# Ranking graph edges by row block: three bins counted in one fp32 word, bases added as 16-bit halves

**Profiler page.** One profiled execution on the slowest core, in us unless ns is written; L12 is line 12 of the kernel. 1 busy time (PEld: TensorE's weight loads), 2 busy tenths in 40 slices (PEclk: granted clock), 3 DMA queues, 4 the chain that ended last, 5 costly groups with the idle time before them and its releaser, 6 DMA issues.

```text
span 4361.8 us, 84188 instructions
## 1 busy us (share of the span) xinstructions
PE 3109.2 (71%) x20541; PEld 2680.3 (61%) x20542; DVE 3371.1 (77%) x10606; ACT 1532.9 (35%) x4535; POOL 2805.6 (64%) x2771
## 2 busy tenths in 40 slices
PE   5959957994898499766455655556666664688888
PEld 4949957884888499665455555555555553354544
DVE  7979998999899899886677777777666666465665
ACT  5938915880795299200000000000000004454543
POOL 0067666667666767677577777777777774775640
PEclk9979988997999799998788888888888887798999
DMA  0011111111111111142432212212212123599983
GB/s 10 0 31 47 44 41 36 42 40 40 40 43 43 35 39 44 47 116 53 112 95 52 53 52 53 53 52 53 53 52 53 53 53 90 52 120 117 129 130 145
DMA packets 150478, 263.20 MB, mean 60 GB/s; under 512 B 48559, under 2 KB 101086, under 8 KB 145086
## 3 DMA queue, kind: packets, MB, share of 16 engines
q0 software_dynamic: 88000, 180.40, 22.6%
q1 hardware_dynamic: 32290, 64.70, 3.9%
q10 hardware_dynamic: 29916, 14.86, 1.2%
HBM read 195.73 MB, written 64.05 MB: 60 GB/s over the span
## 4 chain that ended last, share of the span: by engine, by line
POOL 28%; DVE 25%; issue 19%; PE 16%; DMA 8%; DVEq 4%; POOLq 0%; ACT 0%; ACTq 0%; SPq 0%
POOL arena L523 24%; DVE arena L752 7%; DMA scores<-arena 6%; PE ps_app L1085 5%; POOL arena L539 4%; DVE arena L720 4%; DVE arena L590 3%; DVE arena L675 3%; PE ps_val L1047 3%; PE ps_rank L1021 2%; PE ps_idx L1044 2%; DVE arena L682 2%; PE ps_app L1129 2%; DVEq L720 1%; DVEq L726 1%
## 5 line engine op out<-in xcount | busy, mean ns | idle before, releaser
L1085 PE MATMUL ps_app<-arena 128*128 x11520 | 1651.6, 305 | 829.8 <-SPq L434 369.4
L1085 PEld LDWEIGHTS ps_app<-arena 128*128 128x128 f32 x11520 | 1542.4, 216 | 935.9 <-issue 933.2
L523 POOL DMA_INDIRECT arena<-in_emb,arena x1175 | 1291.2, 1099 | 808.1 <-issue 346.2
L752 DVE TENSOR_TENSOR arena<-arena,ps_app 128x256 f32 x2880 | 1190.9, 414 | 495.4 <-PE ps_app L1085 474.2
L523 POOL DMA_INDIRECT arena<-h_rows,arena x1175 | 1117.2, 951 | 393.0 <-issue 389.9
L720 DVE TENSOR_SCALAR arena<-iota_r,arena 128x256 f32<-128x256 f32 x2880 | 1200.2, 418 | 117.9 <-issue 107.8
L1232 ACT ACTIVATE arena<-arena 125x128 bf16<-125x128 bf16 x3360 | 1061.9, 572 | 132.7 <-DVE arena L673 132.3
L1276 ACT ACTIVATE arena<-arena 128x128 f32 x70 | 20.6, 295 | 1865.7 <-ACTq L1269 1864.2
L1047 PE MATMUL ps_val<-arena 125*128 125x288 bf16 x3600 | 640.8, 287 | 0.0
L539 POOL DMA_INDIRECT arena<-combined_rows,idx x400 | 387.9, 970 | 212.2 <-issue 115.2
L1044 PE MATMUL ps_idx<-arena 125*128 125x288 bf16 x2400 | 495.5, 288 | 19.7 <-ACT arena L1232 19.3
(11 more groups left out here) (196 smaller groups left out, 2233.9 us busy)
## 6 DMA issues: line engine op xcount, KB each, us to landing
scores<-arena SPq DMA_DIRECT2D x32, 1280.0 KB, 21.1
arena<-in_emb,arena POOLq DMA_INDIRECT x1175
arena<-h_rows,arena POOLq DMA_INDIRECT x1175
scores<-arena SPq DMA_DIRECT2D x8, 1130.5 KB, 23.1
arena<-combined_rows,idx POOLq DMA_INDIRECT x400, 14.6
h_rows<-arena SPq DMA_DIRECT2D x1, 6272.0 KB, 23.6
combined_rows<-arena SPq DMA_DIRECT2D x7, 896.0 KB, 8.7
arena<-in_emb ACTq DMA_DIRECT2D x6, 896.0 KB
```

The source lines that it names most:

```text
L523: pool.indirect_dma_start(out=gath[:, at:at + D], out_offset=None, in_=table[:, :], in_offset=bass.IndirectOffsetOnAxis(ap=idx_s[:, TG0[k] ...
L752: ins = dve.tensor_tensor(part, part, ps_app[n][:, u, :], ALU.add)
L1085: ins = pe.matmul(ps_app[b][:, u, r * P:r * P + P], hot[:, b, u, r * P:r * P + P], gath[:, bass.ds(offs[u], D)], start=True, stop=True)
```

**Starting point.**

| what | us |
|---|---|
| median of three runs | 4361.36 (4354.12 to 4364.51) |
| the profiled execution's own time | 4363.56 |
| its span | 4361.8 |
| VectorE busy | 3371.1 (77%) |
| TensorE products busy | 3109.2 (71%) |
| GpSimd busy | 2805.6 (64%) |
| ScalarE busy | 1532.9 (35%) |

**Computes.**

```python
N = emb.shape[0]                       # 12501
h = emb; acc = emb
for _ in range(LAYERS):                # 2
    h = jax.ops.segment_sum(adj_val[:, None] * h[adj_col], adj_row, num_segments=N)
    acc = acc + h
graph_item_embs = acc / (LAYERS + 1)
combined = graph_item_embs[items] + item_features[items]
...
scores = select @ _l2norm(graph_item_embs).T
```

**Modification.** Bins g, g+17 and g+34 share one one-hot (of 17). An edge's entry is weighted by 1, 256 or 65536 by which third its bin is in, so that one fp32 running count holds three 8-bit counts; it is made in three lots of 6, 6 and 5 groups. TensorE adds these over groups, and each edge takes its own byte. The bases of bins (51 now, with two empty) are kept as pairs of 16-bit values in one 32-bit word; ScalarE copies word x one-hot, TensorE adds the halves in bf16, into one bank for each third, and VectorE selects among the three banks. The tables of rows and ring places are 16 bits wide. In the merged loop the 51 base steps are spread over the last 14 turns rather than seven in each of the last seven; TensorE loads the ring places of two turns at once.

```diff
+DG = 3
+GB = -(-NB // DG)
+NBP = DG * GB
+LOTS = [(0, 6), (6, 12), (12, 17)]
+PB = GB
+SPREAD = 14
...
-        tab = sb("tab", [1, TPAD], I32)
-        tab_s = sb("tab_s", [1, TPAD], I32)
+        tab = sb("tab", [1, TPAD], U16)
+        tab_s = sb("tab_s", [1, TPAD], U16)
...
+            first = QUADS[k] - SPREAD
+            for q in range(rounds * TURN, QUADS[k]):
+                if k + 2 < K and q >= first:
+                    if q == first:
+                        rank_first(k + 2)
+                    for g in range(NBP * (q - first) // SPREAD, NBP * (q - first + 1) // SPREAD):
+                        rank_group(k + 2, g)
+                apply_turn(k, 0, q)
...
-            groups = NB // BG
-            for q in range(rounds * TURN, QUADS[k]):
-                if k + 2 < K and q >= QUADS[k] - groups:
-                    if q == QUADS[k] - groups:
-                        rank_first(k + 2)
-                    rank_group(k + 2, q - QUADS[k] + groups)
-                apply_turn(k, 0, q)
...
+                dve.tensor_scalar(upper1[e, 0:c], t0[e, 0:c], float(GB), None, ALU.is_ge)
+                link(dve.tensor_scalar(upper2[e, 0:c], t0[e, 0:c], float(2 * GB), None, ALU.is_ge))
+                dve.tensor_scalar(weight[e, 0:c], upper1[e, 0:c], 255.0, 1.0, ALU.mult, ALU.add)
...
-                for b in range(NB):
-                    ins = dve.tensor_scalar(oh2[:, b, :], binb[e, 0:c], iota_r[e, b:b + 1], None, ALU.is_equal)
+                for g in range(GB):
+                    ins = dve.tensor_scalar(oh2[:, g, :], word[e, 0:c], float(g), None, ALU.is_equal)
...
-                link(dve.tensor_tensor_scan(seen[e, 0:NB * c], ones_f[e, 0:1].to_broadcast([EP, NB * c]),
-                                            oh[e, 0:NB * c], 0.0, ALU.mult, ALU.add))
+                for i, (a, b) in enumerate(LOTS):
+                    w = (b - a) * c
+                    mine = seen[e, i % 2, 0:w]
...
+                    link(dve.tensor_tensor(ohw2, oh2[:, a:b, :],
+                                           weight[e, 0:c].unsqueeze(1).to_broadcast([EP, b - a, c]), ALU.mult))
+                    if i > 1:
+                        dve.wait_ge(s_count, k * len(LOTS) + i - 1)
+                    link(dve.tensor_tensor_scan(mine, ones_f[e, 0:1].to_broadcast([EP, w]), ohw[e, 0:w], 0.0,
+                                                ALU.mult, ALU.add))
+                    link(dve.tensor_copy(tiles_f[e, a:b].unsqueeze(2), mine2[:, :, c - 1:c]))
+                    dve.tensor_tensor(mine, mine, oh[e, a * c:b * c], ALU.mult).then_inc(s_pick, 1)
...
+                link(dve.tensor_scalar(base_h[e, :, 1], tiles_i[e, :], 128.0, None, ALU.add))
+                dve.tensor_copy(base_h[e, :, 0], base_i[e, :]).then_inc(s_base, 1)
+                dve.wait_ge(s_count, (k + 1) * len(LOTS))
+                link(dve.tensor_copy(pk[e, 0:c], ps_count[e, 0:c]))
+                link(dve.tensor_tensor(pk[e, 0:c], pk[e, 0:c], byte[e, 0:c], ALU.bitwise_and))
+                dve.tensor_tensor(r1[e, 0:c], pk[e, 0:c], unit[e, 0:c], ALU.mult)
...
-                link(dve.tensor_copy(pk[e, 0:c], ps_rank[0][e, 0:c]))
+                link(dve.tensor_copy(mine, first))
+                link(dve.copy_predicated(mine, upper1[e, 0:c].bitcast(I16).unsqueeze(2).to_broadcast(halves), second))
+                link(dve.copy_predicated(mine, upper2[e, 0:c].bitcast(I16).unsqueeze(2).to_broadcast(halves), third))
...
-                for b in range(NB):
-                    if b % BG == 0:
-                        pe.wait_ge(s_pick, k * (NB // BG) + b // BG + 1)
-                    pe.matmul(dst, ident_b[e, e], seen2[:, b, :], start=False, stop=False, skip_group_check=True)
+                for i, (a, b) in enumerate(LOTS):
+                    pe.wait_ge(s_pick, k * len(LOTS) + i + 1)
+                    for g in range(a, b):
+                        ins = pe.matmul(ps_count[e, 0:c], ident[e, e], seen[e, i % 2, (g - a) * c:(g - a + 1) * c],
+                                        start=g == 0, stop=g == GB - 1, skip_group_check=True)
+                    ins.then_inc(s_count, 1)
...
-                for u in range(BG):
-                    pe.wait_ge(s_based, k * NB + g * BG + u + 1)
-                    pe.matmul(ps_rank[0][e, 0:c], ident[e, e], picked[e, u, 0:c], start=False, stop=False,
-                              skip_group_check=True).then_inc(s_pickf, 1)
+                c, e, g = CHUNKS[k], slice(0, EP), n % GB
+                pe.wait_ge(s_based, k * NBP + n + 1)
+                pe.matmul(ps_base[n // GB][e, 0:2 * c], ident_b[e, e], picked_b[e, g, 0:2 * c], start=g == 0,
+                          stop=g == GB - 1, skip_group_check=True).then_inc(s_pickf, 1)
...
-                pe.load(slots[b], tab_s[0:1, bass.ds(i * W + (TILE0[k] + h * W), W)])
-                offs = [pe.snap(r, min_val=0, max_val=(GR * W - 1) * D) for r in slots[b]]
+                if b == 0:
+                    pe.load(slots[h // 2 % 2], tab_s[0:1, bass.ds(i * W + (TILE0[k] + h * W), 2 * W)])
+                offs = [pe.snap(r, min_val=0, max_val=(GR * W - 1) * D)
+                        for r in slots[h // 2 % 2][b * W:b * W + W]]
...
-                    for u in range(BG):
-                        act.wait_ge(s_pickf, k * NB + i * BG + u + 1)
-                        b = bass.ds(i * BG + u, 1)
-                        act.activation(picked[e, u, 0:c], oh2[:, b, :].rearrange("p a c -> p (a c)"), ACT.Copy,
-                                       scale=base[e, b]).then_inc(s_based, 1)
-                loop(act, NB // BG, pick_bases)
+                    for u in range(PB):
+                        act.wait_ge(s_pickf, k * NBP + i * PB + u + 1)
+                        act.activation(picked[e, u, 0:c], oh2[:, u, :], ACT.Copy,
+                                       scale=base_w[e, bass.ds(i * PB + u, 1)]).then_inc(s_based, 1)
+                loop(act, DG, pick_bases)
```

More of the change, by code:

```diff
@@ L21 @@
 I32 = mybir.dt.int32
+I16 = mybir.dt.int16
 U16 = mybir.dt.uint16
@@ L35 @@
 FULL, LAST = N // P, N % P
-BG = 7
+DG = 3
+GB = -(-NB // DG)
+NBP = DG * GB
+LOTS = [(0, 6), (6, 12), (12, 17)]
+GP = max(b - a for a, b in LOTS)
+PB = GB
 CHUNKS = [240] * 5
-assert sum(CHUNKS) == EC and NB % BG == 0
+assert sum(CHUNKS) == EC and max(CHUNKS) < 256 and LOTS[-1][1] == GB
 W = 4
@@ L100, in sem @@
             return ctx.enter_context(nc.semaphore(name))
-        WORDS = 46176
+        WORDS = 45624
         arena = sb("arena", [P, WORDS], F32)
@@ L134, in build @@
         vb = view(CMAX // 2, [CMAX], BF16)
-        oh = view(CMAX * NB // 2, [NB * CMAX], BF16)
+        oh = view(CMAX * GB // 2, [GB * CMAX], BF16)
+        word, upper1, upper2, weight = (view(CMAX // 2, [CMAX], BF16) for _ in range(4))
+        unit = view(CMAX, [CMAX], F32)
+        byte = view(CMAX, [CMAX], I32)
         cnt_at = top[0]
-        seen = view(CMAX * NB // 2, [NB * CMAX], F16, at=cnt_at)
-        picked = view(BG * CMAX, [BG, CMAX], F32, at=cnt_at + CMAX * NB // 2)
+        seen = view(2 * GP * CMAX, [2, GP * CMAX], F32, at=cnt_at)
+        ohw = view(CMAX * GP // 2, [GP * CMAX], BF16, at=cnt_at + 2 * GP * CMAX)
+        pick_at = cnt_at + 2 * GP * CMAX + GP * CMAX // 2
+        picked = view(PB * CMAX, [PB, CMAX], F32, at=pick_at)
+        picked_b = view(PB * CMAX, [PB, 2 * CMAX], BF16, at=pick_at)
         oht = view(PR * PW * CAPMAX // 2, [PR, PW, CAPMAX], BF16)
@@ L148, in build @@
         word_at, part_at = cnt_at, cnt_at + CAPMAX
-        top[0] = max(top[0], cnt_at + CMAX * NB // 2 + BG * CMAX)
+        based = view(2 * CMAX, [2 * CMAX], F32, at=cnt_at + 4 * CAPMAX)
+        assert 4 * CAPMAX + 2 * CMAX <= 2 * GP * CMAX
+        top[0] = max(top[0], pick_at + PB * CMAX)
         kept_at, kept = low + ACCW, (2 * ST + 2) * L
@@ L187, in build @@
         assert max(top[0], layers) <= WORDS
[L190 to L195, removed]
+        tiles_i = sb("tiles_i", [P, NBP], I32)
+        tiles_f = sb("tiles_f", [P, NBP], F32)
+        tiles_inc = sb("tiles_inc", [P, NBP], F32)
+        base = sb("base", [P, NBP], F32)
+        upto = sb("upto", [P, NBP], F32)
+        hist = sb("hist", [P, NBP], F32)
+        base_i = sb("base_i", [P, NBP], I32)
+        base_h = sb("base_h", [P, NBP, 2], BF16)
+        base_w = base_h[:].rearrange("p a h -> p (a h)").bitcast(F32)
         past = sb("past", [P, QT, NB - 1], F32)
@@ L230, in build @@
         ps_rank = [bank("ps_rank0"), bank("ps_rank1")]
+        ps_count, ps_base = ps_rank[1][:, 2 * NBP:2 * NBP + CMAX], [ps_rank[0], ps_idx, ps_val]
         ps_app = [ctx.enter_context(nc.psum_tensor(f"ps_app{n}", [P, W, R], F32)) for n in range(2)]
@@ L242, in build @@
         s_pick = sem("ranks_picked")
+        s_count = sem("ranks_summed")
+        s_ranked = sem("ranks_read")
         s_base = sem("bin_bases_made")
@@ L388, in merged @@
         def merged(eng, k, apply_turn, perm_turn, finish, rank_first, rank_group, rank_rest):
```

(141 more changed lines are left out.)

**Forecast.** VectorE was taken to pace the first pass, with TensorE setting the tail of later rankings and GpSimd's gathers the time from the last chunk on. Gains of 2 x 12 + 3 x 19 = 81 us gave 4280 us, range 4250 to 4318.

**After the run.** The edit cost 2.5% of the run time.

The changed kernel takes 4470.61 us (median of four runs, 4468.54 to 4475.85), the kernel before 4359.38 us beside it: the ratio is 1.0254, 95% interval 1.0239 to 1.027. It is 2.5% slower. The profiled execution took 4475.85 us, its span is 4474.1 us.

The account below looks back on a forecast made before the run.

Parts of the forecast that it names:

- fewer one-hots and scanned elements: In the first ranking VectorE keeps 17 of 49 one-hots and 4080 of 11760 scanned elements: 6.2 and 16.1 us less.
- 12 forecast: In each ranking of the first pass, VectorE gets to the bases of bins about 12 us earlier.
- the added operations: In each ranking, some 25 small vector operations and three products by the weights add an estimated 8 to 10 us.
- Chunks 0 and 1: First two chunks of the first pass: earlier bases, unblocked ScalarE picks and a longer rank read gain about 12 us each.
- Chunks 2, 3 and 4: Later rankings: picks spread over 14 turns keep TensorE below VectorE's 2.7 us a turn, gaining about 19 us each.
- The last chunk: From the last chunk on, GpSimd's gathers set the time, 228 in 286 us, and merely start earlier.
- the sum: Over the five chunks of the first pass, 2 x 12 + 3 x 19 = 81 us gained.
- the halving of TensorE's table loads: From the last chunk on, halving these loads changes little, so nothing was counted for it.
- The forecast rival: First pass: gathers can't keep up, shorter rankings become ring waits, added operations stay: 4360 us; chance of slower 0.04.

**Why the prediction was wrong.**

The prediction was 4280 us and faster; measured were 4470.61 us, 2.5% slower. The main cause is the 16-bit tables, which the prediction gave no price at all. VectorE's load of eight table values into registers takes 1.83 us at 16 bits and took 0.60 us at 32 bits, and it stands in VectorE's queue between additions that set the pace of the first pass. With both tables at 32 bits and all else of the change kept, the kernel took 4262.13 us, 2.2% faster than the kernel before, inside the predicted range of 4250 to 4318 us; with only the table of rows narrowed in the kernel before, it took 4530.67 us, where that kernel took 4370.53 us beside it.

Point by point:

- The ranking leaves fewer one-hots and scanned elements (6.2 and 16.1 us less): right. In the first ranking the one-hots went from 9.48 to 2.33 us, and the three scans take 3.16 + 3.16 + 2.66 = 8.98 us against 24.66 us. ScalarE's first pick starts at 43.92 us, before at 54.29 us, so VectorE was 10 us earlier, for 12 forecast: of the 22.8 us saved, the added operations took back some 12 us, where 8 to 10 were estimated.
- Chunks 0 and 1, ranked with no turns beside them, gain about 12 us each: right. The first loop in which edges are moved starts 25.4 us earlier (315.1 to 289.7 us).
- Chunks 2, 3 and 4 gain about 19 us each, as TensorE no longer exceeds VectorE's 2.7 us in seven turns: the mechanism is right, but its gain did not show. A turn in this ranking has four base sums of 0.82 us and 1.80 us of products at full clock, 2.6 us, where it had 4.63 us. Yet the first of the three stretches with such a ranking, from one loop to the next, went only from 145.7 to 142.1 us (the others from 146 to 144 and from 144 to 144 us), since twelve loads of 1.23 us more, 15 us, and TensorE's longer loads lie in it. With both tables at 32 bits it is 123.0 us, a gain of 22.7 us.
- The last chunk is set by GpSimd's gathers and merely starts earlier: nearly right with 32-bit tables (344.0 us before, 348.0 us after), wrong with narrow ones. It took 367.5 us, because VectorE's turns with their longer loads became slower than the gathers: TensorE's products waited 54.8 us for gathered rows before and 15.1 us after, and for VectorE's one-hots 48.4 us before and 81.7 us after (1776 to 2108 and 1861 to 2216 us).
- Register loads have no term in the sum: this is the step that failed. The prediction named only the halving of TensorE's table loads, from the last chunk on, and counted nothing for it; on the narrower tables and on VectorE's loads it was silent. TensorE's loads did halve in number, but each went from 0.332 to 1.921 us; VectorE's, as many as before, became three times as long. The four loops in which edges are moved took about 285 instead of 256 us each, 1141 instead of 1025 us together, 116 us more: more than the whole gain of the ranking.
- The forecast rival, that the gathers could not keep up with shorter rankings, did not happen: with both tables at 32 bits the first pass ended 92 us earlier, for 81 us forecast.

The costs of the two tables do not add up. Widening the table of rows alone brought the ratio to the kernel before from 1.0254 to 0.9953, widening the table of ring places alone to 1.0185, widening both to 0.9781. Both engines take part in each turn, and the slower sets the pace: VectorE's loads hold the loop at 285 us whichever width TensorE's table has; with VectorE's table wide, TensorE's loads hold it at 267 us; with both wide it is 256 us.

In the second pass the longer loads hardly show (1488 us before, 1490 us after), though VectorE's queue was held there as well: its idle time before the one-hots grew from 65.6 to 295.3 us. Before the change TensorE's products waited 309 us there for gathered rows, after it 106 us, so the loads took up time that had been spent waiting.

The price could have been read before the change. The kernel before already read one 16-bit table: TensorE's load of eight such values took 1.926 us, beside VectorE's 0.598 us for eight 32-bit values. Those rows stand in the queues' own entries and not among the busy engines, since register loads aren't counted as busy; on an engine they show only as idle time ended by "issue".

The Trainium skill, in "Runtime: NRT & Kernel Launch", section "Instruction fetch mechanics", gives about 200 ns for each register, even in bulk, for the register loads that the page describes, which are not loads from a kernel's own table on the chip. The 16-bit loads here come near that figure (1.828 us / 8 = 0.23 us), the 32-bit loads don't (0.598 us / 8 = 0.075 us); for these tables the measurement decides.

What stays open: why the narrow load is slow, and whether a load of 32-bit values of the same length would cost the same. With the load written three times in a row, the trace still held 360 loads, so that this wasn't tested. That each narrow load holds VectorE's queue is shown by the idle time before the next one-hots (39.6 us in a loop, before 8.9 us).

**What to carry to other kernels.**

Price every register load on the engine that sets the pace, and by the width of its table: a change of a table's type that saves memory can be a change of the time in that engine's queue. Here it cost time only where that engine set the pace: the first pass lost 116 us in its four loops, the second pass under 3 us. When a line's idle time is ended by "issue", look up the queue's own instructions there; and look in the kernel at hand for a load of the type that the change would use, since its row is the price. When two engines share a turn, undo a suspected cost on both before its size is believed.

**What the runs showed of the hardware that was not expected.**

- Eight 16-bit values took about three times as long to load into registers as eight 32-bit ones: eight took 1.83 us (VectorE) and 1.92 us (TensorE) at 16 bits, 0.598 and 0.591 us at 32 bits; four 32-bit values on TensorE took 0.332 us. Why is not shown.
- A whole kernel can lose 160 us (4370.53 to 4530.67 us) by the type of one small table, with VectorE's one-hots (415 and 418 ns) and additions (412 and 414 ns) as long as before.
- A wait of TensorE in its own queue could cost twice: after one of 2.72 us the granted clock was 0.50 and sixteen products took 3.43 us, beside 1.95 us at a clock of 1.00.
